# A graph layer on one core: who scales which rows, how the first indices are loaded, and how the last rows are grouped

**Profile.** How to read it: one execution, slowest core, us unless ns; L and a number is a source line. 1 busy time by engine, 2 the same in 40 slices (tenths; PEclk the granted TensorE clock), 3 DMA queues, 4 the chain that set the end, 5 groups by cost and what they waited for, 6 DMA issues and landing times.

```text
span 393.6 us, 18011 instructions
## 1 busy us (share of the span) xinstructions
PE 358.6 (91%) x6802; PEld 324.1 (82%) x6802; DVE 369.7 (94%) x1044; ACT 285.1 (72%) x791; POOL 281.6 (72%) x284
## 2 busy tenths in 40 slices
PE   3169999989999999999999999999999999999981
PEld 2047888878999999999998989998999999999971
DVE  6655999999999999999999999999999999999975
ACT  1046776776788787888787878878788878788861
POOL 6777777771688888888888888888888888212120
PEclk9999999999999999999999999999999999999995
DMA  4576889888878989989989989988988888753122
GB/s 87 103 152 129 134 182 212 182 180 206 181 160 178 185 180 183 198 181 201 206 166 231 200 173 198 218 186 177 231 181 176 199 191 164 174 152 98 49 81 78
DMA packets 165601, 66.38 MB, mean 169 GB/s; under 512 B 95213, under 2 KB 165554, under 8 KB 165554
## 3 DMA queue, kind: packets, MB, share of 16 engines
q1 hardware_dynamic: 152762, 58.74, 65.2%
q0 software_dynamic: 6272, 4.83, 9.7%
q10 hardware_dynamic: 6520, 2.26, 2.5%
HBM read 38.46 MB, written 27.33 MB: 167 GB/s over the span
## 4 chain that ended last, share of the span: by engine, by line
PE 66%; DVE 20%; POOL 4%; issue 4%; DMA 3%; ACTq 0%; SPq 0%; ACT 0%; DVEq 0%
PE bank L993 12%; PE bank L1013 11%; PE bank L1001 10%; PE bank L982 10%; PE bank L956 8%; PE bank L1020 8%; PE bank L950 6%; POOL rows L877 4%; DVE onehot L1262 3%; DVE sq_total L1280 3%; DVE ys L1238 3%; DVE total L1229 3%; DVE x_rest L1268 2%; DVE ys L1298 2%; DVE msg_rest L1245 1%
## 5 line engine op out<-in xcount | busy, mean ns | idle before, releaser
L877 POOL DMA_INDIRECT rows<-in_x_dram,src_cols x196 | 212.5, 1084 | 53.2 <-issue 50.4
L1082 ACT ACTIVATE onehot_t<-bank 128x384 bf16<-128x384 bf16 (+1 forms) x261 | 117.9, 491 | 18.4 <-PE bank L956 18.3
L1020 PEld LDWEIGHTS bank<-w,hid_t 128*128 128x128 f32 x522 | 95.5, 190 | 23.1
L886 POOL TENSOR_TENSOR ys<-ys,rstd 128x432 f32<-128x432 f32 x72 | 66.2, 920 | 46.3 <-DVE rstd L1288 45.2
L1020 PE MATMUL bank<-w,hid_t 128*128 128x48 f32 x522 | 82.5, 239 | 0.0
L956 PE MATMUL bank<-ident_b,onehot 128*128 128x128 bf16 (+1 forms) x782 | 73.1, 221 | 8.9 <-DVE onehot L1262 8.5
L1262 DVE TENSOR_SCALAR onehot<-node_of,cat 128x384 bf16<-128x384 f16 x260 | 69.0, 320 | 10.0 <-DMA cat<-edge_table 10.0
L1001 PE MATMUL bank<-cat_t,w 128*128 128x384 f32 (+1 forms) x176 | 71.3, 486 | 0.5 <-ACT cat_t L1070 0.5
L993 PE MATMUL bank<-msg,onehot 128*128 128x48 bf16 (+1 forms) x782 | 69.1, 184 | 2.2 <-DVE msg_low L1252 2.2
L1013 PEld LDWEIGHTS bank<-xs,onehot_t 128*128 128x128 bf16 (+1 forms) x782 | 69.2, 104 | 1.6 <-issue 0.9
L1013 PE MATMUL bank<-xs,onehot_t 128*128 128x48 bf16 (+1 forms) x782 | 69.6, 184 | 0.7 <-ACT onehot_t L1082 0.7
(11 more groups left out here) (109 smaller groups left out, 816.8 us busy)
## 6 DMA issues: line engine op xcount, KB each, us to landing
out_dram<-ys SPq DMA_DIRECT2D x43, 432.0 KB
xs<-in_x_dram SPq DMA_DIRECT2D x78, 216.0 KB
cat<-edge_table SPq DMA_DIRECT2D x261, 40.5 KB
edge_table<-rows SPq DMA_DIRECT2D x65, 121.5 KB
rows<-in_x_dram,src_cols POOLq DMA_INDIRECT x196
rows<-in_edge_attr_dram SPq DMA_DIRECT2D x28, 96.0 KB
xs<-in_x_dram ACTq DMA_DIRECT2D x8, 216.0 KB
rows<-in_edge_attr_dram ACTq DMA_DIRECT2D x1, 384.0 KB, 5.5
```

What stands on the lines that cost most here:

```text
L877: pool.indirect_dma_start(rows[:, t, 0:D], None, x[:, :], bass.IndirectOffsetOnAxis(ap=src_cols[:, t:t + 1], axis=0)).then_inc(xsrc_in[s], 16)
L886: pool.tensor_tensor(y, y, rstd[0:n, v, 0:m].unsqueeze(2).broadcast_to([n, m, D]), ALU.mult).then_inc(normed, 1)
L1020: last = pe.matmul(msg_ps[:, k * D:(k + 1) * D], hid_t[:, v % SMALL, k * P:(k + 1) * P], w2[:, :], start=False, stop=(k == blocks - 1))
L1082: act.activation(onehot_t[0:n, v % SMALL, k, 0:jj * P], onehot_ps[k % 2][0:n, 0:jj * P], ACT.Copy).then_inc(onehot_t_ready, 1)
```

**Timings so far.**

- time, median of 3 runs: 395.75 us (394.97 to 395.84)
- profiled execution: its time, its span: 395.34 us, 393.6 us
- TensorE matmul busy: 358.6 us, 91%
- VectorE busy: 369.7 us, 94%
- ScalarE busy: 285.1 us, 72%
- GpSimd busy: 281.6 us, 72%
- chain that ended last: TensorE 66%, VectorE 20%, GpSimd 4%, issue 4%, DMA 3%
- granted TensorE clock, mean: 0.989

**Computes.**

```python
def gnn(x, edge_index, edge_attr, W1, b1, W2, b2):
    src, dst = edge_index
    tmp = jnp.concatenate([x[dst], x[src], edge_attr], axis=1)   # 48 + 48 + 32 = 128
    msg = jax.nn.relu(tmp @ W1 + b1) @ W2 + b2
    return jax.ops.segment_sum(msg, dst, num_segments=100000)

def layernorm(x, eps=1e-5):
    m = jnp.mean(x, -1, keepdims=True); v = jnp.var(x, -1, keepdims=True)
    return (x - m) / jnp.sqrt(v + eps)

out = layernorm(x + gnn(x, (src, dst), edge_attr, W1, b1, W2, b2))
```

**Modification.** Which supers VectorE scales is now said by a rule: the first four, the last four, and every super whose number is 1 modulo 4; GpSimd scales the others. GpSimd gathers 12 supers ahead of its scale instead of 14. The indices of the first three tiles are loaded from DRAM straight as columns, by three DMAs issued by ScalarE ahead of its other loads. The 160 nodes left over become the third block of the last super (53 partitions with three nodes and one with a single node), so there are 87 supers, all of three blocks; the last one's rows are loaded and stored by three DMAs each.

```diff
-LEAD = 14
+LEAD = 12
-FIRST_SCALED = 12
+FIRST_SCALED = 4
+DVE_EVERY = 4
 LAST_SCALED = 4
+LAST_PARTS = 3
...
-    RJ = 2
-    RP = REST // RJ
-    assert RP * RJ == REST and RP <= P and 0 < FULL % SUPER
+    REST_P = REST // J
+    REST_J = REST - REST_P * J
+    assert NB % SUPER == 0 and 0 < REST_P < P and 0 < REST_J < J
     FULL_SUPERS = FULL // SUPER
-    NS = FULL_SUPERS + 2
+    NS = NB // SUPER
...
+        src_first = sb("src_first", [P, GROUP], I32)
...
         def shape_of(g):
-            if isinstance(g, int) and g == NS - 1:
-                return RP, 1, RJ
-            return BP, FULL % SUPER if isinstance(g, int) and g == NS - 2 else SUPER, J
+            return BP, SUPER, J
...
+        def scaled_by_dve(g):
+            return g < FIRST_SCALED or g % DVE_EVERY == 1 or g >= NS - LAST_SCALED
+
         def wait_scaled(eng, g):
-            if FIRST_SCALED <= g < NS - LAST_SCALED:
-                eng.wait_ge(normed, g - FIRST_SCALED + 1)
-            else:
-                eng.wait_ge(dve_normed, g + 1 if g < FIRST_SCALED else g + 1 - (NS - LAST_SCALED - FIRST_SCALED))
+            by_dve = sum(scaled_by_dve(k) for k in range(g + 1))
+            if by_dve:
+                eng.wait_ge(dve_normed, by_dve)
+            if g + 1 > by_dve:
+                eng.wait_ge(normed, g + 1 - by_dve)
...
+        def last_rows(table, tile):
+            w, first, s = J * D, FULL * BLOCK, (NS - 1) % BODY
+            before, here = (SUPER - 1) * w, (NS - 1) * SUPER
+            return ((table[0:first, :].rearrange("(b p j) d -> p b (j d)", p=BP, j=J)[:, here:FULL, :],
+                     tile[:, s, 0:before].rearrange("p (b m) -> p b m", b=SUPER - 1)),
+                    (table[first:first + REST_P * J, :].rearrange("(p j) d -> p (j d)", j=J),
+                     tile[0:REST_P, s, before:before + w]),
+                    (table[first + REST_P * J:N, :].rearrange("(p j) d -> p (j d)", j=REST_J),
+                     tile[REST_P:REST_P + 1, s, before:before + REST_J * D]))
...
+                if t == GROUP:
+                    pool.wait_ge(src_placed, 1)
+                cols = src_first if t < GROUP else src_cols
                 pool.indirect_dma_start(rows[:, t, 0:D], None, x[:, :], bass.IndirectOffsetOnAxis(
-                    ap=src_cols[:, t:t + 1], axis=0)).then_inc(xsrc_in[s], 16)
+                    ap=cols[:, t:t + 1], axis=0)).then_inc(xsrc_in[s], 16)
...
-            pool.wait_ge(src_placed, 1)
+            pool.wait_ge(src_first_in, 16 * GROUP)
...
-            for g in range(FIRST_SCALED, NS):
+            for g in range(NS):
                 for gathered in range(gathered, tiles_for(g + LEAD)):
                     gather_xsrc(gathered)
                 gathered = tiles_for(g + LEAD)
...
-                if g < NS - LAST_SCALED:
+                if not scaled_by_dve(g):
                     scale(g)
...
+            for t in range(GROUP):
+                act.dma_start(src_first[:, t:t + 1], src[t * P:(t + 1) * P].rearrange("(p a) -> p a", a=1)).then_inc(src_first_in, 16)
             load_ends(act, 0, src, src_in)
...
             def scale_some(g, r, v):
-                if FIRST_SCALED <= g < NS - LAST_SCALED:
+                if not scaled_by_dve(g):
                     return
```

More of the change, by code:

```diff
@@ L425, in gnn_resnorm_kernel @@
     EREST = E - EP * EC
-    assert NS % PAIR == 0 and BODY % PAIR == 0
+    assert NS % PAIR == 1 and BODY % PAIR == 0
     assert EP == P - 1 and 0 < EREST < EC
@@ L524, in gnn_resnorm_kernel @@
         node_of = sb("node_of", [P, BLOCK], F16)
-        short_node_i = sb("short_node_i", [P, REST], I32)
-        short_node_of = sb("short_node_of", [P, REST], F16)
         ones_b = sb("ones_b", [P, P], BF16)
@@ L560, in gnn_resnorm_kernel @@
         src_in = sem("src_in")
+        src_first_in = sem("src_first_in")
         next_shifted = sem("next_shifted")
@@ L635, in shape_of @@
         def shape_of(g):
-            if isinstance(g, int) and g == NS - 1:
-                return RP, 1, RJ
-            return BP, FULL % SUPER if isinstance(g, int) and g == NS - 2 else SUPER, J
+            return BP, SUPER, J
         def first_block(g):
-            return FULL if isinstance(g, int) and g == NS - 1 else g * SUPER
+            return g * SUPER
         def walk(eng, stages, looped=True):
@@ L668, in walk @@
                     run(stage, *divmod(t - k, BODY))
+        def scaled_by_dve(g):
+            return g < FIRST_SCALED or g % DVE_EVERY == 1 or g >= NS - LAST_SCALED
         def wait_scaled(eng, g):
-            if FIRST_SCALED <= g < NS - LAST_SCALED:
-                eng.wait_ge(normed, g - FIRST_SCALED + 1)
-            else:
-                eng.wait_ge(dve_normed, g + 1 if g < FIRST_SCALED else g + 1 - (NS - LAST_SCALED - FIRST_SCALED))
-        def dram_rows(table, g, supers=1):
[L679 to L691, removed]
+            by_dve = sum(scaled_by_dve(k) for k in range(g + 1))
[3 more added lines that the diff above has]
+                eng.wait_ge(normed, g + 1 - by_dve)
@@ new lines, in dram_rows, with sbuf_rows @@
+        def dram_rows(table, g, supers=1):
+            return table[0:FULL * BLOCK, :].rearrange("(b p j) d -> p b (j d)", p=BP, j=J)[:, g * SUPER:(g + supers) * SUPER, :]
+        def sbuf_rows(tile, s, supers=1):
+            return tile[:, s:s + supers, :].rearrange("p s (b m) -> p (s b) m", b=SUPER)
+        def last_rows(table, tile):
[7 more added lines that the diff above has]
+                     tile[REST_P:REST_P + 1, s, before:before + REST_J * D]))
@@ L812, in load_nodes @@
                     sp.wait_ge(sum_done, g - BODY + 1)
-                sp.dma_start(sbuf_rows(xs, g, v), dram_rows(x, g)).then_inc(x_in[v], 16)
-            def store(g):
[L817 to L822, removed]
+                if g < NS - 1:
+                    sp.dma_start(sbuf_rows(xs, v), dram_rows(x, g)).then_inc(x_in[v], 16)
+                    return
+                for there, here in last_rows(x, xs):
+                    sp.dma_start(here, there).then_inc(x_in[v], 16)
+            def store(g):
+                v = g % BODY
+                if g == NS - 1:
+                    wait_scaled(sp, g)
+                    for there, here in last_rows(out, ys):
+                        sp.dma_start(there, here).then_inc(y_out[v // PAIR], 16)
+                elif g % PAIR == 0:
+                    wait_scaled(sp, g + PAIR - 1)
+                    sp.dma_start(dram_rows(out, g, PAIR), sbuf_rows(ys, v, PAIR)).then_inc(y_out[v // PAIR], 16)
             def nodes_behind(g):
@@ L843, in _ @@
                 pairs = len(range(s, NS // PAIR, BODY // PAIR))
-                sp.wait_ge(y_out[s], 16 * (pairs + 1 if s == (NS // PAIR - 1) % (BODY // PAIR) else pairs))
+                sp.wait_ge(y_out[s], 16 * (pairs + LAST_PARTS if s == (NS - 1) % BODY // PAIR else pairs))
             with sp.If(needed > 0):
@@ L859, in _ @@
                                fill=1.0, base=0, channel_multiplier=1).then_inc(consts, 1)
-            pool.iota(short_node_i[:, :], pattern=[[1, RJ], [RJ, RP]], base=0, channel_multiplier=0).then_inc(consts, 1)
             pool.wait_ge(const_base, 2)
@@ L906, in _ @@
             with pool.If(needed > 0):
-                pool.wait_ge(dve_normed, FIRST_SCALED + LAST_SCALED)
+                pool.wait_ge(dve_normed, sum(scaled_by_dve(g) for g in range(NS)))
                 general_engine["gpsimd"](pool)
@@ L918, in _ @@
             turn_ends(0, src_turned)
-            pe.wait_ge(consts, 10)
+            pe.wait_ge(consts, 9)
             pe.wait_ge(dst_floated, 1)
@@ L1063, in _ @@
                 act.wait_ge(xsrc_in[g], 16 * GROUP)
-                act.dma_start(sbuf_rows(xs, g, g), dram_rows(x, g)).then_inc(x_in[g], 16)
+                act.dma_start(sbuf_rows(xs, g), dram_rows(x, g)).then_inc(x_in[g], 16)
             act.wait_ge(weights_in, 48)
@@ L1091, in copy_last_onehot @@
                 n, blocks, jj = shape_of(g)
-                if blocks == SUPER:
-                    copy_block(g, v, 2)
+                copy_block(g, v, 2)
             def relu(g, r, v):
@@ L1154, in _ @@
             note(dve.tensor_copy(ident_b[:, :], ident[:, :]))
-            dve.wait_ge(consts, 9)
+            dve.wait_ge(consts, 8)
             note(dve.tensor_copy(reach[:, :], reach_i[:, :]))
@@ L1209, in _ @@
             dve.tensor_copy(fell[:, :], bank[3][0:1, 0:1]).then_inc(fell_kept, 1)
-            note(dve.tensor_copy(short_node_of[:, :], short_node_i[:, :]))
             dve.wait_ge(b2_in, 16)
@@ L1256, in make_onehot @@
                 n, blocks, jj = shape_of(g)
-                nodes = node_of if jj == J else short_node_of
                 dve.wait_ge(row_in[v], rows_in(g, r))
@@ L1261, in make_onehot @@
                 for k in range(blocks):
-                    last = dve.tensor_scalar(onehot[:, v, k, 0:n * jj], nodes[:, 0:n * jj], float((first_block(g) + k) * BLOCK),
```

(3 more changed lines are left out.)

**Effect.** New time over old: 0.9952, so close to no change.

The changed kernel took 393.89 us, median of 5 runs (392.88 to 394.31), against 395.55 us beside it: 1.7 us less, a ratio of 0.9952 with a 95% interval of 0.9934 to 0.9970. The profiled execution took 393.95 us with a span of 392.2 us, so the traces differ by 1.4 us both in time and in span.

A forecast was written before the change was run, and what follows sets the result against it. TensorE, with VectorE as full, was taken to bound the middle, and VectorE alone the early supers. 395.75 - 1.6 (start) - 3.8 (early supers) + 0.5 (after last gather) - 0.7 (end) = 390.1 us, range 386.5 to 394.5.

The forecast's parts named there:

- the middle: Each fourth super: VectorE's 0.53 us scale replaces 0.52 us of standing still, net nothing; after the last gather 0.5 us lost.
- The rival that was written down: Scales ahead of TensorE's sums: all 18 later VectorE scales reach the path, 9.5 us, time 399.2 us; slower given 0.07.
- the early supers: Supers 4 to 11 take on the middle's pattern, 3.99 instead of 4.47 us each: 3.8 us gained.
- the start: GpSimd's first gather waits 2.36 us for turned indices; loading three columns straight from DRAM gains 1.6 us.
- the end: End of the kernel: one pipeline step fewer, but a fuller last one and three stores; 0.7 us gained as an allowance.
- VectorE is as full: Middle of the run: TensorE never rests and VectorE is equally full; no size given.

**Why the prediction came out faster but much too large.**

The forecast was 390.1 us, 5.6 us less; it came out as 393.89, 1.7 us less. The direction was right, and two of its four terms. The one that failed is the middle.

**The cause.** The change makes VectorE scale every fourth super, as the last operation of its step, so the scale stands ahead of the row sums and of the centring of the next super. A super is three blocks of nodes and one step of the pipeline. TensorE's first add of a following super goes into the bank that this centring reads, and waits for it. In an ordinary super the centring ends only 0.1 to 0.25 us before TensorE is there (after the change it ended at 201.60 for an add at 201.70; before, at 208.95 for one at 209.18). A scale of 0.53 us ahead of it does not fit, and TensorE stood still 12 times between 120 and 320 us, 5.2 us in all by the weight loads' record. That is the whole loss there: from one bias matmul to the next, 38 of TensorE's 50 steps in this stretch took 3.94 to 3.95 us, as every step does with the middle scales left out, and the 12 others 4.30 to 4.45 us. Over supers 13 to 83 the middle took 283.11 instead of 279.05 us. With the same scale moved behind the centring, and nothing else changed, the kernel took 389.38 us, a ratio of 0.9874 (0.9834 to 0.9914) to the kernel before, against 0.9952 (0.9934 to 0.9970) with the scale where the change put it. With VectorE's middle scales left out it took 385.35 us, and the middle 276.02.

**The step that failed: in the middle, "0.53 us of scale replaces 0.52 us of standing still, so nothing is gained or lost while gathers last".** Both sizes were right and so was the exchange: in the kernel before, VectorE's msg_rest, the first operation of its split of the messages for TensorE, took 0.82 instead of 0.30 us in the super where GpSimd's scale fell after three gathers, 12 times in 50 (one of them 1.36 us long), and with the change never. But the two delays stand in different places, and equal lengths were taken for equal prices. The old one lay behind the centring and ahead of the split, and cost TensorE little: the middle took 279.05 us against 276.02 with neither that collision nor a scale on VectorE, 3.03 us for 14 collisions or 0.22 us each. The new one lay ahead of the centring and cost 7.09 us over the same stretch, 0.39 us for each of its 18 scales. From super 13 to 73, about where the gathers end, the change lost 3.2 us (243.00 against 239.79 us) where nothing was forecast; from there to super 83 it lost 0.85 us (40.11 against 39.26), where 0.5 us was allowed for scales that replace no collision.

What the old collision cost can be read in the timelines of TensorE and VectorE in the kernel before, around the msg_rest that started at 208.87 us. L1030 is the bias matmul of each step, L982 the add into the bank that the centring reads, L993 the sums that need the split, and `msg_low` the last operation of the split:

```profile
205.18 0.23 PE L1030 MATMUL bank<-b_parts,ones_b 128*128 128x144 bf16 x1
205.24 0.35 PE L982 MATMUL bank<-xs,ident_b 128*128 128x432 bf16 x1
...
206.28 0.33 PE L956 MATMUL bank<-ident_b,onehot 128*128 128x128 bf16 x3
206.45 0.19 PE L993 MATMUL bank<-msg,onehot 128*128 128x48 bf16 x1
...
210.14 0.30 DVE L1252 TENSOR_TENSOR msg_low<-msg_rest 128x144 bf16<-128x144 f32 x1
210.22 0.33 PE L956 MATMUL bank<-ident_b,onehot 128*128 128x128 bf16 x3
210.49 0.20 PE L993 MATMUL bank<-msg,onehot 128*128 128x48 bf16 x1
...
213.18 0.23 PE L1030 MATMUL bank<-b_parts,ones_b 128*128 128x144 bf16 x1
213.31 0.36 PE L982 MATMUL bank<-xs,ident_b 128*128 128x432 bf16 x1
```

The sums started 0.27 instead of 0.17 us behind the operation ahead of them, just after the split had ended at 210.44, and the add of the next super 0.13 instead of 0.06 us behind its own. So the collision did hold TensorE up, by some 0.2 us: most of its 0.52 us fell into slack.

The rival that was written down named the mechanism: the long msg_rest has slack, the scale ahead of the sums has none, so all 18 scales reach the path, 9.5 us, and the time is 399.2 us. It let the full 0.53 us of each scale through and gave no credit for the old collision; 0.39 us came through, and the collision's 3.0 us came back, so the net was 4.1 and not 9.5 us.

**Right: the early supers.** With VectorE no longer scaling supers 4 to 11 but for two, 3.8 us were to be gained, from a step of 4.47 us that falls to 3.99; from super 5 to 13 it was 36.26 to 32.24 us, 4.0.

**Right: the start.** 1.6 us were to be gained by loading the first three index columns straight from DRAM; the first gather moved from 5.85 to 4.14 us and super 5 by 1.41 us. With the start and the merged last super alone the kernel took 393.73 us, a ratio of 0.9971 (0.9954 to 0.9988).

**A small miss: the end.** 0.7 us was allowed for one pipeline step fewer (the kernel before has 88 supers: 86 of three blocks, one of two and the short one; now there are 87); the stretch from super 83 to the end took 18.65 instead of 18.68 us. VectorE's last operation did end sooner, 387.73 instead of 389.52 us, but most of that is the 1.4 us by which super 83 came earlier, and from there to the end of the span it was 4.5 instead of 4.1 us. The last super now has three stores to be issued; that they are the reason is not shown.

**What the rule was worth.** With GpSimd scaling all supers from 4 to 82, and no every-fourth rule, the kernel took 389.42 us (ratio 0.9861, 0.9827 to 0.9894), close to the forecast for the change itself. So GpSimd did not need the relief: the collision it was to end cost 2.7 to 3.0 us in the whole middle, and VectorE's scale in the place that the change gave it 7.1.

**A reading that misled.** "VectorE is as full" as TensorE was taken from busy shares. From 120 to 320 us these are, one row for each kernel, after the change, with the scale behind the centring, and with the middle scales left out (columns: stretch, its length, busy us of TensorE, its weight loads, VectorE, ScalarE and GpSimd with counts, granted clock, DMA share, GB/s):

```profile
120.00:320.00 200.00, 196.92 (x3858) 180.87 (x3855) 199.23 (x557) 160.49 (x447) 154.01 (x150) 1.00 0.87 190
```

```profile
120.00:320.00 200.00, 200.00 (x3929) 183.67 (x3926) 199.65 (x567) 162.73 (x453) 160.29 (x152) 1.00 0.87 191
```

```profile
120.00:320.00 200.00, 200.00 (x3971) 185.57 (x3969) 199.41 (x560) 164.25 (x457) 156.28 (x153) 1.00 0.88 193
```

VectorE reads 199.2 to 199.7 us whether it has the scales or not, and whether it holds TensorE up or not: on this engine an operation's record overlaps its neighbour's, and with every start close behind the last one the share says nothing of the room left. TensorE's record tells more, but not all: it has 3.1 us of idle time after the change and none in the other two, though one of these takes 3.988 us a super and the other 3.943. The scale behind the centring still holds TensorE up, by about 0.09 us at the sums and 0.06 at the next add, start to start, 12 times in this stretch, and its busy time covers that.

**What to carry to other kernels.**

Price an operation that is moved onto a full engine by its place in that engine's order, not by its length: find the next operation that the bounding engine waits for, read how long before its use it ends, and take as lost what of the new operation does not fit in there (here 0.53 us less 0.1 to 0.25 us of slack, 0.28 to 0.43 us, against 0.39 measured). If an operation has no hurry, as the scale of a finished super has none, put it right behind the last result that the bounding engine is waiting for. A stall that a change removes is worth what the bounding engine lost by it, here 3.0 us in 279, and not the stall's own length times its count, which would be 14 x 0.52 = 7.3 us.

**What the hardware showed.**

GpSimd's scale (two SBUF inputs) and VectorE's msg_rest (two SBUF inputs) did not run side by side here. In the kernel with GpSimd's scale from super 4 on, GpSimd's ran from 210.80 to 211.73 us, and the msg_rest that started at 211.07 ended at 211.90 with 0.83 us instead of 0.30; a row sum or a centring of VectorE, which read PSUM or have one SBUF input of that size, kept their 0.54 to 0.61 us in those steps. The Trainium skill states this in "SBUF — State Buffer", section "Who interferes with whom": a VectorE instruction with two SBUF inputs contends with a GpSimd instruction that reads SBUF. The same section calls the ports that the two engines share an exclusive lock and says that the order of issue decides which of them is blocked. The trace agrees: the msg_rest started second, and ended 0.17 us after GpSimd's scale. The price on the path was another number: some 0.5 us on VectorE at each block, and 2.7 to 3.0 us for 14 blocks in 70 supers, about 0.2 us each, against the kernel that has neither the blocks nor a middle scale on VectorE.
